# A graph network kernel: three places for edge attributes, loaded on both halves of the partitions, and a rebuilt opening and edge stage

### What is the reference?

```python
for k in range(3):
    e = edge_attr @ edge_W[k] + edge_b[k]
    msg = relu(x[src] + e)
    agg = segment_sum(msg, dst, num_segments=n)
    z = (1.0 + eps[k]) * x + agg
    h = relu(batch_norm_k(z @ W1[k] + b1[k]))
    x = relu(layer_norm(h @ W2[k] + b2[k], ln_g, ln_b))
out = layer_norm_plain(x_in + x)
```

### Which lines change?

- **Slots.** Each kind has three slots for attributes (`ATTR_SLOTS`), none of them in `rows`: for the sorted kind in `hot_p`, `hot_s` and the end of `z_sum` (tiles that the layers use later), for the other kind in a new tile `attr_x`.
- **Loads.** `load_attr` issues two DMAs a tile, the same 64 features to partitions 0 to 63 and to 64 to 127, three steps ahead of their use where it was two. The two splits of `split_attr` work on all 128 partitions, so the third part is there on both halves, and ScalarE copies only the second part: one ACTIVATE a kind and step where there were two. The copy for the other kind stands behind the emptying of banks 0 to 3.
- **Order of VectorE.** In the edge stage a step first empties banks 4 to 7 and then splits the attributes of the step after next. The second and third group of places are cut into seven pieces, one a step, from steps 1 and 14. Window columns, batch norm constants and b2 follow at steps 8 to 11, `hots_of` is cut into three pieces, `split_x` into nine, `build_hots` into four.
- **Opening.** The weights' parts are made first, behind a wait for their own load alone. `less_s` and its 32 matmuls go: TensorE counts `one_s`, made in four parts, with `tri` and `ones_b` (32 matmuls), and VectorE makes the running sum over slices with a copy and five shifted additions. The first attributes are split while TensorE counts; the engines branch once the flag is there; the first group of places is made behind the branch.
- **End of the edge stage.** GpSimd fetches the 16 tiles of body 0's other kind between the scatters of bodies 9 to 12. SyncE loads body 0's 0/1 windows within the last four steps and its first sorted terms before the last store has landed. TensorE's two first picks wait only for banks 0 to 3. The steps on TensorE are unrolled where they were a loop. REL_BODY goes from 11 to 10.

```diff
-REL_BODY = 11
+REL_BODY = 10
...
-RANKS_AT = {0: 1, 3: 2}
+RANKS_FROM = {1: 1, 14: 2}
+RANK_STEPS = 7
+SPLIT_FROM = 32
+ATTR_SLOTS = 3
+SCAN_PAD = 16
 
...
-        attr_t = rows
+
+        attr_x = sb("attr_x", [P, ATTR_SLOTS, QUAD * P])
+        attr_t = ((hot_p[:, :, :].rearrange("p h w -> p (h w)"),
+                   hot_s[:, :, :].rearrange("p h w -> p (h w)").bitcast(f32)[:, 0:QUAD * P],
+                   scratch_end[:, 0:QUAD * P]),
+                  tuple(attr_x[:, n, :] for n in range(ATTR_SLOTS)))
         attr_r = terms[:, 6:8, :]
+        rest_s = attr_x[:, 0:2, :]
...
+        def load_attr(eng, n, kind):
+
+            b, q, slot = 2 * (n // BLOCK_QUADS) + kind, n % BLOCK_QUADS, n % ATTR_SLOTS
+            for half in range(2):
+                eng.dma_start(attr_t[kind][slot][half * EDGE_FEAT:(half + 1) * EDGE_FEAT, :],
+                              attr[b * EDGE_FEAT:(b + 1) * EDGE_FEAT, q * QUAD * P:(q + 1) * QUAD * P]
+                              ).then_inc(attr_loaded[kind][slot], 16)
...
-                if n + 2 < LAYER_QUADS:
-                    load_attr(sp, 2 * ((n + 2) // BLOCK_QUADS) + 1, (n + 2) % BLOCK_QUADS, 2 + q % 2)
+                if n + ATTR_SLOTS < LAYER_QUADS:
+                    load_attr(sp, n + ATTR_SLOTS, 1)
...
-                        if q == 1 and j >= 3:
+                        if q == 0 and j >= 3:
                             store_hots(j - 3)
                         if q == 1 and j == REL_BODY:
                             store_rel(0)
+                        if j == BODIES - 1:
+                            load_scatter(0, q)
...
-                for n in range(2):
-                    sp.wait_ge(ep_stored[n], 16 * (LAYER_QUADS // 2 + 1))
+                sp.wait_ge(ep_stored[0], 16 * (LAYER_QUADS // 2 + 1))
+                for q in range(3):
+                    load_sorted(0, q)
+                sp.wait_ge(ep_stored[1], 16 * (LAYER_QUADS // 2 + 1))
+                sp.wait_ge(attr_mid, 2 * LAYER_QUADS)
                 for q in range(BLOCK_QUADS):
-                    load_terms(0, q)
+                    load_other(0, q)
+                load_sorted(0, 3)
...
+                        if q == 1 and j >= BODIES - BLOCK_QUADS:
+                            gather(0, x, 0, j - (BODIES - BLOCK_QUADS))
                 for l, source in enumerate([x] + tables):
                     if l >= 1:
                         pool.wait_ge(table_early, 16 * EARLY_NODES * l)
                         pool.wait_ge(table_ready, 16 * (NODE_TILES - EARLY_NODES) * l)
-                    for j in range(BODIES):
+                    for j in range(l == 0, BODIES):
                         for q in range(BLOCK_QUADS):
-                            u = (l * BODIES + j) * BLOCK_QUADS + q
...
+            def second_part(n, kind):
+
+                bottom = attr_t[kind][n % ATTR_SLOTS][EDGE_FEAT:P, :]
+                act.wait_ge(attr_rest, 2 * n + kind + 1)
+                nc.scalar.activation(high(bottom, QUAD * P), high(attr_r[EDGE_FEAT:P, kind, :], QUAD * P),
+                                     ACT.Copy).then_inc(attr_mid, 1)
+
+            second_part(0, 0)
+            second_part(0, 1)
...
-                    second_part(n + 1)
+                    second_part(n + 1, 0)
...
-                if n + 2 < LAYER_QUADS:
-                    load_attr(act, 2 * ((n + 2) // BLOCK_QUADS), (n + 2) % BLOCK_QUADS, q % 2)
+                if n + ATTR_SLOTS < LAYER_QUADS:
+                    load_attr(act, n + ATTR_SLOTS, 0)
+                if n + 1 < LAYER_QUADS:
+                    second_part(n + 1, 1)
...
+            def split_attr(n):
+
+                for kind in range(2):
+                    slot, m = n % ATTR_SLOTS, 2 * n + kind
+                    whole, left = attr_t[kind][slot], attr_r[:, kind, :]
+                    dve.wait_ge(attr_loaded[kind][slot], (n // ATTR_SLOTS + 1) * 32)
+                    if n >= 1:
+                        dve.wait_ge(attr_mid, m - 1)
+                    nc.vector.tensor_tensor(left, whole, high(whole, QUAD * P), ALU.subtract).then_inc(attr_rest, 1)
+                    dve.wait_ge(attr_rest, m + 1)
+                    nc.vector.tensor_tensor(low(whole, QUAD * P), left, high(left, QUAD * P),
+                                            ALU.subtract).then_inc(attr_low, 1)
...
+            for q in range(BLOCK_QUADS):
+                tiles = slice(q * QUAD, (q + 1) * QUAD)
+                nc.vector.tensor_tensor(
+                    one_s.rearrange("p (g t) s -> p g t s", t=BLOCK_TILES)[:, :, tiles, :],
+                    iota_f[:, 0:SLICES].unsqueeze(1).unsqueeze(1).to_broadcast(some_slices),
+                    bucket[:, :].rearrange("p (g t) -> p g t", t=BLOCK_TILES)[:, :, tiles].unsqueeze(3)
+                    .to_broadcast(some_slices), ALU.is_equal).then_inc(one_ready, 1)
...
+            split_attr(0)
 
 
             dve.wait_ge(ranks_filled, 1)
-            counted = bank(1, BODIES * SLICES).rearrange("p (g s) -> p g s", s=SLICES)
+            step(nc.vector.tensor_copy(scan[0][:, :, SCAN_PAD + 1:], bank(1, BODIES * SLICES)
+                                       .rearrange("p (g s) -> p g s", s=SLICES)[:, :, 0:SLICES - 1]))
+            for n in range(5):
+                of, to, back = scan[n % 2], scan[1 - n % 2], SCAN_PAD - 2 ** n
+                step(nc.vector.tensor_tensor(to[:, :, SCAN_PAD:], of[:, :, SCAN_PAD:], of[:, :, back:back + SLICES], ALU.add))
+            counted = scan[1][:, :, SCAN_PAD:]
...
+            dve.wait_ge(flag_ready, 1)
+            general = dve.value_load(flag[0:1, 0:1])
...
             with dve.If(general == 0):
-                split_attr(0)
+                dve.wait_ge(weights_loaded, 16 * 8)
+                split_attr(1)
+                for part in range(3):
+                    same(*RANK_GROUPS[0], part)
+                for part in range(4):
+                    places(*RANK_GROUPS[0], part)
                 for n in range(LAYER_QUADS):
-                    if n in RANKS_AT:
-                        same(*RANK_GROUPS[RANKS_AT[n]])
-                        places(*RANK_GROUPS[RANKS_AT[n]])
-                    if n + 1 < LAYER_QUADS:
-                        split_attr(n + 1)
                     staged(n)
-                    g, q = n // BLOCK_QUADS - 2, n % BLOCK_QUADS
-                    if q == BLOCK_QUADS - 1 and g >= 0:
-                        hots_of(g)
-                        if (g + 1) * BLOCK_TILES == P:
+                    if n + 2 < LAYER_QUADS:
+                        split_attr(n + 2)
+
+                    for start, group in RANKS_FROM.items():
+                        if start <= n < start + 3:
+                            same(*RANK_GROUPS[group], n - start)
+                        elif start + 3 <= n < start + RANK_STEPS:
+                            places(*RANK_GROUPS[group], n - start - 3)
+                    if n == 8:
+                        columns_of_windows()
+                        normalisation()
+                    if 9 <= n < 9 + B2_PARTS:
+                        bias_part(n - 9)
+
+                    g, piece = divmod(n - 2 - 2 * BLOCK_QUADS, BLOCK_QUADS)
+                    if g >= 0 and piece < 3:
+                        hots_of(g, (0, 1, 3)[piece], (1, 3, 4)[piece])
+                        if (g + 1) * BLOCK_TILES == P and piece == 0:
                             turn_rel(0)
-                    if g == REL_BODY - 3 and q < len(CHUNKS):
-                        split_x(0, [q])
-                    if g == BODIES - 3 and 1 <= q <= 2:
-                        build_hots(0, q - 1)
+                    if SPLIT_FROM <= n < SPLIT_FROM + 3 * len(CHUNKS):
+                        split_x(0, [(n - SPLIT_FROM) // 3], [(n - SPLIT_FROM) % 3])
+                    if n == 46:
+                        build_hots(0, 0, 0, 2)
+                    if n == 47:
+                        build_hots(0, 0, 2)
+                    if n == 49:
+                        build_hots(0, 1, 0, 2)
+                    if n == 51:
+                        build_hots(0, 1, 2)
+                hots_of(BODIES - 3, 3)
+
+                dve.sem_inc(tables_ready, 1)
...
-            pe.wait_ge(one_ready, 1)
...
+            for t in range(BLOCK_TILES):
+                if t % QUAD == 0:
+                    pe.wait_ge(one_ready, t // QUAD + 1)
+                for b, weights in enumerate((tri, ones_b)):
+                    ins = nc.tensor.matmul(bank(b, BODIES * SLICES).rearrange("p (g s) -> p g s", s=SLICES), weights[:, :],
+                                           one_s[:, t::BLOCK_TILES, :], start=t == 0, stop=t == BLOCK_TILES - 1,
+                                           skip_group_check=True)
...
-            pe.wait_ge(tables_ready, 1)
+            pe.wait_ge(flag_ready, 1)
...
-                    slot = 2 * kind + q % 2
-                    pe.wait_ge(attr_mid, n * 4 + (2 * kind + 2))
+                    pe.wait_ge(attr_mid, n * 2 + (kind + 1))
...
```

(17 more changed lines are left out.)

261 lines of the change are left out of this document (129 added, 132 removed).

### Where does the old version spend its time?

How to read it: one execution, slowest core, us unless ns; L and a number is a source line. 1 busy time by engine, 2 the same in 40 slices (tenths; PEclk the granted TensorE clock), 3 DMA queues, 4 the chain that set the end, 5 groups by cost and what they waited for, 6 DMA issues and landing times.

```text
span 1435.2 us, 37167 instructions
## 1 busy us (share of the span) xinstructions
PE 1258.2 (88%) x13834; PEld 1026.2 (72%) x13834; DVE 1033.8 (72%) x1909; ACT 648.9 (45%) x1254; POOL 888.0 (62%) x842
## 2 busy tenths in 40 slices
PE   2479988888879779999999589999999699999996
PEld 1245444444435478888989589999999598999995
DVE  7866666666687668889898565666666747777876
ACT  0246554554455333444444334454455344454543
POOL 0135555555546577777776177777775577777771
PEclk9689999999989989999999899999999799999997
DMA  7147766677757788778788657776777577777772
GB/s 159 46 169 261 244 233 228 235 242 237 235 191 251 241 243 247 231 238 249 239 243 250 219 152 218 227 232 211 228 230 221 142 234 219 214 238 235 231 219 53
DMA packets 253558, 309.83 MB, mean 216 GB/s; under 512 B 53837, under 2 KB 170623, under 8 KB 253415
## 3 DMA queue, kind: packets, MB, share of 16 engines
q1 hardware_dynamic: 205566, 212.24, 47.7%
q0 software_dynamic: 33280, 82.06, 17.7%
q10 hardware_dynamic: 14569, 13.53, 3.9%
HBM read 200.17 MB, written 107.55 MB: 214 GB/s over the span
## 4 chain that ended last, share of the span: by engine, by line
PE 43%; POOL 16%; DVE 14%; issue 13%; ACT 9%; ACTq 2%; DMA 2%; DVEq 0%; SPq 0%; POOLq 0%
PE ps L1442 17%; POOL rows L637 15%; PE ps L1471 4%; PE ps L1461 4%; PE ps L1412 3%; PE ps L1413 3%; PE ps L1414 3%; PE ps L1415 3%; PE ps L1416 3%; DVE hot_stage L1040 3%; ACT region L694 3%; ACT rows L681 2%; ACT rows L684 1%; PE ps L1480 1%; DVE terms L1013 1%
## 5 line engine op out<-in xcount | busy, mean ns | idle before, releaser
L637 POOL DMA_INDIRECT rows<-table_dram,src_i x416 | 433.9, 1043 | 187.3 <-issue 144.6
L621 POOL DMA_INDIRECT srt_dram<-region,pos_i x208 | 231.8, 1115 | 264.8 <-ACT region L698 216.7
L1442 PE MATMUL ps<-xs,early_words 125*128 125x128 bf16 x2720 | 253.5, 222 | 13.2 <-issue 13.2
L637 POOL DMA_INDIRECT rows<-x_dram,src_i x208 | 220.1, 1058 | 64.0 <-issue 61.6
L1442 PE MATMUL ps<-xs,region 125*128 125x128 bf16 x2584 | 238.6, 221 | 16.8 <-issue 14.7
L1442 PE MATMUL ps<-xr,early_words 125*128 125x128 bf16 x1360 | 243.8, 222 | 0.0
L1442 PEld LDWEIGHTS ps<-xs,early_words 125*128 125x128 fp8e4 x2720 | 219.7, 99 | 13.8 <-issue 13.8
L1442 PE MATMUL ps<-xr,region 125*128 125x128 bf16 x1292 | 229.2, 220 | 0.0
L1442 PEld LDWEIGHTS ps<-xs,region 125*128 125x128 fp8e4 x2584 | 206.8, 98 | 17.2 <-issue 15.0
L1412 PE MATMUL ps<-wf,rows 128*128 128x384 bf16 x416 | 146.1, 351 | 78.3 <-ACT region L694 58.1
L1112 DVE TENSOR_TENSOR terms<-ps,terms 128x512 f32<-128x512 f32 x156 | 107.5, 689 | 127.2 <-PE ps L1442 120.5
(11 more groups left out here) (143 smaller groups left out, 2497.1 us busy)
## 6 DMA issues: line engine op xcount, KB each, us to landing
ep_dram<-terms SPq DMA_DIRECT2D x52, 768.0 KB, 4.3
terms<-srt_dram SPq DMA_DIRECT2D x156, 256.0 KB
terms<-ep_dram SPq DMA_DIRECT2D x156, 256.0 KB
early_words<-hotrow_dram SPq DMA_DIRECT2D x156, 104.0 KB
region<-kept_dram SPq DMA_DIRECT2D x13, 576.0 KB
early_words<-kept_dram SPq DMA_DIRECT2D x13, 576.0 KB
region<-kept_dram SPq DMA_DIRECT2D x13, 560.0 KB
early_words<-kept_dram SPq DMA_DIRECT2D x13, 560.0 KB
```

The lines of the kernel that those rows point to most:

```text
L621: pool.indirect_dma_start(srt, bass.IndirectOffsetOnAxis(ap=pos_i[:, c:c + 1], axis=0), stage_s[:, q, t, :], None).then_inc(scattered[q], 16)
L637: pool.indirect_dma_start(rows[:, q, t * FEAT:(t + 1) * FEAT], None, source, bass.IndirectOffsetOnAxis(ap=src_i[:, c:c + 1], axis=0),).the ...
L1442: ins = nc.tensor.matmul(bank(q)[:, c:c + FEAT], hot_g[v % 2][0:SLICE, h, at:at + P], x_part(part, FIRST[t] + k), start=k == 0 and part == ...
```

### How fast was the old version?

| what | value |
|---|---|
| profiled execution, own time | 1437.05 us |
| its span, first to last instruction | 1435.2 us |
| median of the three timed runs | 1434.17 us |
| mean granted TensorE clock (share of full speed) | 0.938 |
| busy: TensorE, VectorE, ScalarE, GpSimd | 88%, 72%, 45%, 62% |
| chain that ended last, by engine | PE 43%, POOL 16%, DVE 14%, issue 13%, ACT 9% |

### What was predicted before the run?

Limits differ by stretch: VectorE's setup in the opening, a VectorE-ScalarE-TensorE loop in the edge stage, GpSimd's late fetches at layer 0. 1437.05 - 40.3 - 56.6 - 15 = 1325.2, forecast 1325 us, range 1309 to 1368.

### Faster or slower?

Faster: a run takes 7.9% less time than it did.

The changed kernel takes 1324.63 us (median of 8 runs, 1319.82 to 1327.82) where the kernel before takes 1438.03 us (median of 8 runs on the same chip, 1432.91 to 1440.26). The ratio is 0.921, with a 95% interval of 0.919 to 0.923: faster. The forecast was 1325 us, its range 1309 to 1368. The total was met. Two of the three terms behind it were not: one was 10.6 us too small, the other 10.9 us too large. That they cancelled is luck.

A forecast was written before the change was run, and what follows sets the result against it.

The forecast's parts named there:

- Term 1: Opening: shorter VectorE work lets step 4 start at 57.4 us instead of 97.75; -40.3 us.
- Rival C: Opening gains less, as early steps may wait for attribute loads or places; half the opening's gain, 1345 us; chance 0.10.
- Term 2: Edge stage, the 48 steps behind the opening: pace falls from 8.27 to 7.05 us a step; -56.6 us.
- the limits: Edge stage, per step: TensorE 6.75, VectorE 6.8, DMA 6.8, GpSimd 5.7 (7.0 in the last 16), ScalarE 3.0 us.
- I take 7.05 us a step, 0.25 to 0.3 above the floor, for pieces that collide, and 2 us once: Edge stage: assumed pace with a surcharge on every step; the 2 us for the relative indices' turn at body 10.
- Rival B: Edge stage: DMA or GpSimd sets the pace, denser VectorE stalling scatters; 7.75 us a step, 1363 us; chance 0.24.
- Term 3: Start of layer 0: early fetches and an earlier first clear of body 0 save time; -15 us.
- of the 14.6 us of excess I take 12 back: Layer 0's first four bodies: 14.6 us too long; GpSimd's early fetches give back 12, ends 4 and 14.6.
- The other part of the term, the first clear: Start of body 0: first clear about 9.5 us behind the last emptying instead of 12.6; 3 us back.
- rival D: Edge stage: attribute tiles come late in every step; pace 11.65 us, 1546 us in all; chance 0.04.

The follow-up runs named there:

- e5: Changed kernel with window columns, batch norm constants and b2's parts made ahead of step 0's emptying, as in the opening before; 1334.04 us, ratio 0.928.
- e4: Changed kernel with VectorE's third group of places, window columns, norm constants and b2 spread over other steps, nearly all without hot windows; 1320.78 us, ratio 0.919.
- e3: Changed kernel with each body's hot windows made in one piece every fourth step; the turn of the relative indices moved too; 1341.66 us, ratio 0.933.
- e8: Changed kernel with a third load of each attribute tile, into a spare tile nobody reads; 1352.97 us, ratio 0.942.
- e1: Changed kernel with body 0's sixteen fetches behind the last scatter again, as before the change; 1331.06 us, ratio 0.927.
- e9: Changed kernel with attributes laid out twice in DRAM, so one DMA of 128 partitions loads a tile instead of two of 64; 1322.05 us, ratio 0.921.
- e2: Changed kernel with each attribute tile loaded and split on partitions 0 to 63 alone and two ScalarE copies per kind; 1327.66 us, ratio 0.925.
- e12: Changed kernel with one load a tile, two ScalarE copies, VectorE's extra pieces moved to lighter steps, body 0's terms loaded in turn; 1320.18 us, ratio 0.920.

### Why was the prediction right in the total, and where it was wrong?

**Term 1, opening: right.** Flag at 27.34 + 0.15 = 27.5 for a forecast of 28.1, TensorE's first edge matmul at 28.45 for 29, step 4 at 58.26 for 57.4; -39.5 for -40.3. The weights' parts began at 3.95. e5 confirms the premise, that VectorE's time ahead of the first emptying counts in full (9.06 us more there, 10.07 at the end of the stage). Rival C did not come: no wait for attributes stands in the first steps.

**Term 2, the 48 steps: the limits right, the pace mis-sized.** The step that was off is "I take 7.05 us a step, 0.25 to 0.3 above the floor, for pieces that collide, and 2 us once". Measured are 6.87 us with the turn of the indices in it, so 0.15 above a floor of 6.72. Spread over the stage the price was wrong: 29 of the 51 intervals between emptyings are 6.7 us to the tenth, and the 7.1 us above 51 x 6.72 lie at few places, some 2.4 in steps 9 to 13 (e4 takes them away), 1.0 in steps 14 to 21, 0.8 in 36 to 41, and 2.7 at step 46, where the `ep` store comes late. A piece that collides costs its excess once, and slack elsewhere takes up part of it, as the 8.0 and 5.5 of e3 show. Expected and measured together: -56.6 and -67.2.

The limits were named well. The splits on 128 partitions take the 0.68 us that those on 64 took (17.79 in after, 226.76 before). TensorE sets the pace at clock 1.00, and the DMA share is 0.97 (forecast "above 0.9"; the demand of 6.8 us a step came out at 6.66). Rival B did not come at this load, but it stands close: two more loads a step, and the engines are full and the pace is theirs (e8). Its other half, scatters stalled beside a denser VectorE, did not come either: the mean went from 1.115 to 1.094 us. What a scatter costs goes with the instruction of VectorE that it overlaps most, and not with how busy VectorE is. Beside the hot windows (`hot_stage<-iota_f,meta_s`) the mean scatter took 1.76 us before (20 of them), 1.35 in after (15) and 2.23 in e3 (14), where the windows are whole; beside the emptying it took 0.96 and 0.97, as beside an idle VectorE. The change added no hot windows and cut them into pieces. The Trainium skill (SBUF — State Buffer, SBUF: two separate sides) has GpSimd kept from the ports that it shares with VectorE by an instruction in a two-port mode, and, where the instruction of GpSimd reads SBUF, also by one with two inputs in SBUF. The hot windows have both inputs there, the emptying has one in PSUM, so these means fit; the prediction took the rule as one on any denser VectorE, which they do not bear out.

**Term 3, start of layer 0: wrong.** The step "of the 14.6 us of excess I take 12 back" failed. It put the excess of the first four bodies on GpSimd's backlog, because the chain there named GpSimd and because its own pace (21.7 us) was near a body's (22.6). The other part of the term, the first clear, was right: 8.9 us behind the last emptying where it was 12.6, 3.7 back for a forecast of 3. But bodies 0 to 3 took 104.3 us for 105.0: 0.7 where 12 were expected, and -4.1 for -15 in all. The clears say where: 30.3, 23.5, 27.7 and 22.8 us a body in after, and 31.9, 23.1, 27.8 and 22.3 before. Body 0 gained 1.6 us. It is held by the loads of its first terms, which stand behind the last `ep` store: TensorE is idle for 7.13 us, the granted clock is 0.77 through the body. e1 puts the fetches' part at 6 to 9 us. Before, the waits that ended body 0's first additions were a load of terms (5.85 us, at 505.78) and then a fetch (2.43 us, at 508.90):

```profile
505.78 0.69 DVE L1112 TENSOR_TENSOR terms<-ps,terms 128x512 f32<-128x512 f32 x1 [5.85 <-DMA terms<-srt_dram]
508.90 0.69 DVE L1119 TENSOR_TENSOR terms<-rows,terms 128x512 f32<-128x512 f32 x1 [2.43 <-DMA rows<-x_dram,src_i]
```

With the fetch done early, the load of the other kind's terms took its place, 2.52 us for 2.43. And the longer wait ahead of both, for the sorted terms, stood in the trace of before already; the prediction did not read these two rows. Waits for fetches there were, as the prediction had it: seven in bodies 0 to 3 before (507 to 612 us, below), and none in after. But their 10.3 us gave back 0.7.

```profile
DVE terms L1119 <- DMA rows<-x_dram,src_i: 10.3, 7, 2.7
```

The rest of the excess is body 2's. It took 24.5 to 27.8 us in the thirteen kernels from after on, at clock 0.88 in after and 1.00 in e9; what decides between the two is open. The same holds for bodies 0 to 3 as a whole, which took 98.6 us in e4, 99.0 in e8, 100.3 in e3 and 107.0 in e1; longer stages tended to be followed by a shorter start. GpSimd's backlog explains that for e2 and e12 (5.2 and 5.3 us of waiting for the last scatter); for the others it is open.

Layers 1 and 2 changed by under 1 us (598.8 us from layer 1's first clear to the end before, 599.4 after), within the 3 that were allowed. One reading of the prediction was off without a part in the sum: rival D has "each tile" as four DMAs where it was two; a tile is two where it was one, a step four where it was two.

**What each part was worth.** The largest parts by their undoing: third place 25 us, hot windows in pieces some 5 (the run shows 17, 12 of them from a turn of the indices that its edit also moved), splits behind the emptying and a step further ahead 12, setup work out of the opening 9, early fetch 6 to 9, ScalarE's order up to 5, the second load on the upper half nothing that can be measured. They need not add up, and the opening's own shortening (`less_s`, the places) was undone in no run; its 39.5 us are read from the traces alone.

### What carries over to other kernels?

A chain names the engine that came last, not the one that holds the next: before a stall is booked as a gain, read the two rows on either side of it, and ask which wait stands second. A piece of side work in a pipelined step costs only what it exceeds the step's slack by, once and where it stands; so spread the pieces over steps and sum the excess of each instead of charging a surcharge to all. When a stage is limited by an engine at 0.98 of its time, look next at how full the others are: here the DMA engines stood at 0.97, and an edit that added 15% to their work cost 28 us. And when one part of a change is undone to price it, look what else moved: the whole hot window looked like 17 us until the place of one small step behind it was read.

### What did the runs show that was not expected?

- DMA engines at a share of 0.97 hardly slow this pipeline with its three places: 323 GB/s of loads, stores and scatters together, TensorE busy for 98% of the stage. At 1.02 they hold 333 GB/s and the pace is theirs; an `ep` store of 768 KB then lands after 9.2 us, where it took 5.7 at 0.97 and 4.6 at 0.87 (e12). The Trainium skill (DMA: Bandwidth & Descriptors, Where 436 GB/s comes from) puts HBM's limit for one core at about 358 GB/s; the stage of e8, with every engine busy, moved 333 on average, 7% less, and 307 to 361 in single stretches of 20 us. Whether the engines themselves or the memory behind them made the packets last so long, no run shows.
- Splitting a transfer into two halves of the partitions costs nothing beyond its bytes that could be measured: e9 and after have the same share and rate, and times that can't be told apart.
- Behind the 7.13 us in which TensorE stands at the start of body 0, its granted clock is 0.77 on average over the body's 30.3 us, a mixture of 1.2 and 2.4 GHz; over body 2 it is 0.88, and in the later bodies, from 501 us, 1.00.
